# Attention scores from float32r halves on 48 rows a head, two heads at a time in two 64-row tiles

**Profiler page.** How to read it: one execution, slowest core, us unless ns; L and a number is a source line. 1 busy time by engine, 2 the same in 40 slices (tenths; PEclk the granted TensorE clock), 3 DMA queues, 4 the chain that set the end, 5 groups by cost and what they waited for, 6 DMA issues and landing times. The chain is left out here.

```text
span 1066.9 us, 20922 instructions
## 1 busy us (share of the span) xinstructions
PE 850.4 (80%) x5586; PEld 501.1 (47%) x5587; DVE 635.2 (60%) x1062; ACT 533.5 (50%) x1278; POOL 368.9 (35%) x518
## 2 busy tenths in 40 slices
PE   0688803899998999998999999979199999993675
PEld 0577701333433433333343333332088888883564
DVE  4767553867776677765777777750544444441554
ACT  1344500166654756655665766657544544452443
POOL 5544510033321332123212332223035555553555
PEclk9989965599999999999999999998599999997666
DMA  6477828145532554335433555111613322332665
GB/s 183 132 258 251 283 87 126 35 79 101 101 52 53 100 101 63 68 74 101 68 73 63 100 100 85 37 51 51 216 47 100 106 94 94 99 99 95 186 212 172
DMA packets 90590, 117.16 MB, mean 110 GB/s; under 512 B 13968, under 2 KB 67472, under 8 KB 90512
## 3 DMA queue, kind: packets, MB, share of 16 engines
q1 hardware_dynamic: 77328, 84.63, 35.6%
q0 software_dynamic: 8960, 27.34, 7.4%
q10 hardware_dynamic: 4224, 4.19, 1.2%
HBM read 67.42 MB, written 48.30 MB: 108 GB/s over the span
## 5 line engine op out<-in xcount | busy, mean ns | idle before, releaser
L666 ACT ACTIVATE prob<-ps_s 128x512 f32<-128x512 f32 (+3 forms) x768 | 319.6, 502 | 223.3 <-PE ps_s L770 221.4
L686 DVE TENSOR_REDUCE neg_max<-ps_ring 128x1 f32<-128x640 f32 (+6 forms) x352 | 350.3, 1028 | 135.0 <-PE ps_ring L755 132.4
L751 PE MATMUL ps_ring<-k_stack,q_stack 96*128 96x512 bf16 (+3 forms) x768 | 204.2, 345 | 39.0 <-DMA k_stack<-parts_scratch 26.0
L770 PE MATMUL ps_s<-q_stack,k_stack 99*128 99x512 bf16 (+3 forms) x768 | 215.7, 338 | 14.7 <-issue 6.7
L636 POOL TENSOR_SCALAR_AFFINE_SELECT prob<-prob 128x512 f32<-128x512 f32 x128 | 80.7, 636 | 392.2 <-ACT prob L666 390.6
L784 PE MATMUL ps_o<-prob,v_ext 128*32 128x512 f32 (+3 forms) x1536 | 162.0, 502 | 17.9 <-POOL prob L636 17.7
L770 PEld LDWEIGHTS ps_s<-q_stack,k_stack 99*128 99x128 bf16 x768 | 66.1, 98 | 153.3 <-ACT prob L666 118.9
L751 PEld LDWEIGHTS ps_ring<-k_stack,q_stack 96*128 96x128 bf16 x768 | 72.8, 100 | 105.9 <-DVE neg_max L686 31.6
L755 PE MATMUL ps_ring<-mask_b,ident_b 128*128 128x128 bf16 x512 | 109.9, 230 | 0.0
L929 DVE TENSOR_TENSOR sh_lo<-ps_sh,sh_hi 128x256 fp32r<-128x256 f32 x72 | 30.6, 425 | 86.1 <-ACT sh_hi L884 86.1
L906 POOL DMA_INDIRECT y_scratch<-slot_out,slot_in x72 | 71.6, 994 | 27.4 <-issue 23.3
(11 more groups left out here) (147 smaller groups left out, 1353.8 us busy)
## 6 DMA issues: line engine op xcount, KB each, us to landing
parts_scratch<-part SPq DMA_DIRECT2D x96, 128.0 KB, 2.8
q_stack<-parts_scratch SPq DMA_DIRECT2D x96, 128.0 KB
k_stack<-parts_scratch SPq DMA_DIRECT2D x96, 128.0 KB
slots_scratch<-we_raw POOLq DMA_DIRECT2D x8, 1156.5 KB, 7.6
slot_in<-slots_scratch SPq DMA_DIRECT2D x72, 128.5 KB, 2.1
rows<-xn_scratch SPq DMA_DIRECT2D x32, 256.0 KB, 7.9
y_in<-y_scratch SPq DMA_DIRECT2D x32, 256.0 KB, 2.7
attn<-in_x SPq DMA_DIRECT2D x8, 512.0 KB, 4.4
```

The lines of the kernel that those rows point to most:

```text
L666: nc.scalar.activation(prob[:, s % P_SETS, h, :w], ps_s[:, score_bank(s, h), :w], ACT.Exp, scale=SCALE).then_inc(exp_done, 1)
L686: nc.vector.tensor_reduce(neg_max[:, gg % 2, h:h + heads, j], src, AX.X, ALU.max, negate=True).then_inc(ring_free, 1)
L751: nc.tensor.matmul(ps_ring[:, slot, at_:at_ + cw], q, k_stack[:PR, buf, h0 + hh, c:c + cw], start=True, stop=not diagonal)
L770: nc.tensor.matmul(ps_s[:, score_bank(s, h), :w], k_stack[:SR, g % STACKS, h, P * i:P * (i + 1)], q_stack[:SR, g % STACKS, h, first:first ...
```

**Starting point.**

| what | value |
|---|---|
| measured time, median of 3 runs | 1067.78 us (1066.48 to 1070.13) |
| span of the profiled execution | 1066.9 us |
| TensorE matmul busy | 850.4 us (80%) |
| VectorE busy | 635.2 us (60%) |
| ScalarE busy | 533.5 us (50%) |
| GpSimd busy | 368.9 us (35%) |
| TensorE clock granted, 230 to 700 us | 0.99 of full |

**Reference program.**

```python
def reference(x, Wq, bq, Wk, bk, Wv, bv, Wo, bo, Wr, Wg, Wu, Wd):   # x: 4 x 1024 x 256, float32
    xn = layernorm(x)
    q, k, v = heads(xn @ Wq + bq), heads(xn @ Wk + bk), heads(xn @ Wv + bv)   # 16 heads of 16
    scores = where(causal, q @ k.T * 16 ** -0.5, -inf)                         # 1024 x 1024 a head
    attn = (softmax(scores) @ v) merged over heads @ Wo + bo
    top2, sel = top_k(xn @ Wr, 2)                                              # of 8 experts
    moe = sum over the two chosen experts of prob * ((clip(silu(xn @ Wg[e]), -7, 7) * (xn @ Wu[e])) @ Wd[e])
    return x + attn + moe
```

**Change tried.** q and k are split into two float32r halves instead of three bfloat16 parts, one by ScalarE and one by VectorE; GpSimd has no part in it. A stack holds three products of 16 rows (48 rows) a head, with two rows for the maxima, 50 in all. Two heads lie in one stack, at partitions 0 and 64, and the matmuls of the two are issued one behind the other, into different PSUM banks. The causal mask is added by two 64-row, 64-column matmuls a head instead of one of 128 rows and 128 columns. The stacks and the DRAM scratch are float32, and the maxima units are cut at 512 key columns, with a minimum over the two cuts for the later query tiles.

```diff
 
-Q_PARTS = [0, 0, 0, 1, 1, 2]
-K_PARTS = [0, 1, 2, 0, 1, 0]
+Q_PARTS = [0, 0, 1]
+K_PARTS = [0, 1, 0]
 PR = D * len(Q_PARTS)
-SR = PR + 3
+SR = PR + 2
+HALF = P // 2
+PAIRS = HG // 2
...
         def rounds(engine, body):
 
...
+                        for r, half in enumerate((qk_hi, qk_lo)):
                             sp.dma_start(parts_view[r, q, k, par][:, bass.ds(it, 1)],
-                                         part[:, par, r, q, k].rearrange("p (o t) -> p o t", o=1)).then_inc(stored[par], 16)
+                                         half[:, par, q, k].bitcast(F32).rearrange("p (o t) -> p o t", o=1)).then_inc(stored[par], 16)
             rounds(sp, body)
...
                         wait(act, stored[par], PARTS_STORED * it)
-                        nc.scalar.activation(part[:, par, 0, q, k], ps_qk[:, q, k], ACT.Identity,
-                                             bias=m["qk_bias"][:, q, k:k + 1]).then_inc(part0_ready, 1)
-                        if u:
-                            second_part(n, par, u - 1)
-                    second_part(n, par, len(units) - 1)
-
-            def second_part(n, par, u):
-                q, k = units[u]
-                act.wait_ge(rest_ready, 4 * n + u + 1)
-                nc.scalar.activation(part[:, par, 1, q, k], rest[:, par, q, k], ACT.Copy).then_inc(part1_ready, 1)
+                        nc.scalar.activation(qk_hi[:, par, q, k], ps_qk[:, q, k], ACT.Identity,
+                                             bias=m["qk_bias"][:, q, k:k + 1]).then_inc(qk_hi_ready, 1)
...
-                        dve.wait_ge(part0_ready, 4 * n + u + 1)
-                        wait(dve, part2_ready, 4 * (n - 1))
-                        nc.vector.scalar_tensor_tensor(out=rest[:, par, q, k], in0=ps_qk[:, q, k],
-                                                       scalar=m["qk_bias"][:, q, k:k + 1], in1=part[:, par, 0, q, k],
-                                                       op0=ALU.add, op1=ALU.subtract).then_inc(rest_ready, 1)
+                        dve.wait_ge(qk_hi_ready, 4 * n + u + 1)
+                        nc.vector.scalar_tensor_tensor(out=qk_lo[:, par, q, k], in0=ps_qk[:, q, k],
+                                                       scalar=m["qk_bias"][:, q, k:k + 1],
+                                                       in1=qk_hi[:, par, q, k].bitcast(F32),
+                                                       op0=ALU.add, op1=ALU.subtract).then_inc(qk_lo_ready, 1)
...
-                    wait(pool, stored[par], PARTS_STORED * it)
-                    for u, (q, k) in enumerate(units):
-                        wait_alone(pool, part1_ready, 4 * n + u + 1, m["passed"])
-                        nc.gpsimd.tensor_tensor(part[:, par, 2, q, k], rest[:, par, q, k], part[:, par, 1, q, k],
-                                                ALU.subtract).then_inc(part2_ready, 1)
...
-MAX_UNITS = [(j, h, n) for j in range(QT) for n in (4 if j < 2 else 2 if j < 4 else 1,) for h in range(0, HG, n)]
+
+
+def key_width(j, c):
+    return min(SW, P * (j + 1) - SW * c)
+
+
+MAX_UNITS = [(j, c, p, n) for j in range(QT) for c in range(1 if j < QT // 2 else 2)
+             for n in (PAIRS if key_width(j, c) <= SW // 2 else 1,) for p in range(0, PAIRS, n)]
+LAST_UNIT = len(MAX_UNITS) - 1
 AHEAD = 4
 
-ROWS_BEHIND = 16
...
             return SW
-        j, _, heads = MAX_UNITS[r[2]]
-        return (j + 1) * P * heads + P
+        j, c, _, pairs = MAX_UNITS[r[2]]
+        return (key_width(j, c) + P) * pairs
...
-        view = parts_dram.rearrange("r a b (g h d) t -> a r (b g) d h t", g=NG, d=D)
-        LOADS = 16 * 2 * len(Q_PARTS)
+        view = parts_dram.rearrange("r w b (g p a d) t -> w r a (b g) d p t", g=NG, p=PAIRS, a=2)
+        LOADS = 16 * 2 * 2 * len(Q_PARTS)
...
                     for r, part in enumerate(parts):
-                        sp.dma_start(stk[D * r:D * (r + 1), buf], view[which, part, n]).then_inc(loaded[g % 2], 16)
+                        for a in range(2):
+                            at = HALF * a + D * r
+                            sp.dma_start(stk[at:at + D, buf].bitcast(F32), view[which, part, a, n]).then_inc(loaded[g % 2], 16)
 
             def max_rows(k2, g):
 
                 sp.wait_ge(split_ready, k2)
-                for r in range(3):
-                    sp.dma_start(q_stack[PR + r:PR + r + 1, g % STACKS].rearrange("o h (j t) -> o (h j) t", t=P),
-                                 max_part[:, g % 2, r]).then_inc(max_loaded[g % 2], 16)
+                for a in range(2):
+                    for r in range(2):
+                        at, rows_of = HALF * a + PR + r, HG * QT // 2
+                        sp.dma_start(q_stack[at:at + 1, g % STACKS].bitcast(F32).rearrange("o p (j t) -> o (p j) t", t=P),
+                                     max_part[rows_of * a:rows_of * (a + 1), r].bitcast(F32)).then_inc(max_loaded[g % 2], 16)
             def load_rows(n, it, g):
 
...
-                    j, h, heads = MAX_UNITS[u]
-                    w = (j + 1) * P
-                    stride = 1024 // heads if j else P
-                    if heads == 2:
-                        stride = 512
-                    src = ps_ring[:, slot, :heads * stride].rearrange("p (h w) -> p h w", h=heads)[:, :, :w]
-                    nc.vector.tensor_reduce(neg_max[:, gg % 2, h:h + heads, j], src, AX.X, ALU.max,
-                                            negate=True).then_inc(ring_free, 1)
+                    j, c, p0, pairs = MAX_UNITS[u]
+                    w = key_width(j, c)
+                    src = ps_ring[:, slot].rearrange("p (a x) -> p a x", a=2)[:, :, :pairs * w].rearrange(
+                        "p a (r w) -> p a r w", r=pairs)
+                    dst = neg_late[:, gg % 2, :, p0:p0 + pairs, j - QT // 2] if c else neg_max[:, gg % 2, :, p0:p0 + pairs, j]
+                    top = nc.vector.tensor_reduce(dst, src, AX.X, ALU.max, negate=True)
+                    if u == LAST_UNIT:
+                        top.then_inc(reduced, 1)
+                        dve.wait_ge(reduced, n + ahead + 1)
+                        first = neg_max[:, gg % 2, :, :, QT // 2:]
+                        nc.vector.tensor_tensor(first, first, neg_late[:, gg % 2], ALU.min).then_inc(ring_free, 1)
+                    else:
+                        top.then_inc(ring_free, 1)
                 elif kind == "turn":
 
                     src = ps_ring[:HG * QT, slot, :P]
-                    mp, rest = max_part[:, gg % 2], max_rest[:]
-                    before = 4 * (n + ahead)
+                    mp = max_part[:]
+                    before = 2 * (n + ahead)
 
                     nc.vector.tensor_copy(mp[:, 0], src).then_inc(split, 1)
                     dve.wait_ge(split, before + 1)
-                    nc.vector.tensor_tensor(rest, src, mp[:, 0], ALU.subtract).then_inc(split, 1)
+                    nc.vector.tensor_tensor(mp[:, 1], src, mp[:, 0].bitcast(F32), ALU.subtract).then_inc(split, 1)
                     dve.wait_ge(split, before + 2)
-                    nc.vector.tensor_copy(mp[:, 1], rest).then_inc(split, 1)
-                    dve.wait_ge(split, before + 3)
-                    nc.vector.tensor_tensor(mp[:, 2], rest, mp[:, 1], ALU.subtract).then_inc(split, 1)
-                    dve.wait_ge(split, before + 4)
                     dve.sem_inc(split_ready, 1)
                     dve.sem_inc(ring_free, 1)
                 else:
...
-                j, h0, heads = MAX_UNITS[u]
+                j, c, p0, pairs = MAX_UNITS[u]
                 if u == 0:
                     pe.wait_ge(loaded[gg % 2], LOADS * (group_pairs(it, gg) + 1))
-                buf = gg % STACKS
-                stride = P if heads == 4 and j == 0 else 256 if heads == 4 else 512
-                for hh in range(heads):
-                    q = q_stack[:PR, buf, h0 + hh, P * j:P * (j + 1)]
-                    w = (j + 1) * P
-                    for c in range(0, w, SW):
-                        cw = min(SW, w - c)
-                        at_ = hh * stride + c
-                        diagonal = c + cw == w
-                        nc.tensor.matmul(ps_ring[:, slot, at_:at_ + cw], q, k_stack[:PR, buf, h0 + hh, c:c + cw],
-                                         start=True, stop=not diagonal)
-
-                    at_ = hh * stride + w - P
-                    last = nc.tensor.matmul(ps_ring[:, slot, at_:at_ + P], m["ident_b"][:], m["mask_b"][:],
-                                            start=False, stop=True)
+                buf, w = gg % STACKS, key_width(j, c)
+                diagonal = SW * c + w == P * (j + 1)
+                for r in range(pairs):
+                    for a in range(2):
+                        rows_a = slice(HALF * a, HALF * a + PR)
+                        at_ = SW * a + w * r
+                        last = nc.tensor.matmul(ps_ring[:, slot, at_:at_ + w], q_stack[rows_a, buf, p0 + r, P * j:P * (j + 1)],
```

(103 more changed lines are left out.)

9 lines of the change are left out of this document (4 added, 5 removed).

**Estimate beforehand.** TensorE was taken to set the pace in attention, with VectorE (24.3 us a group) and ScalarE (21.0) limiting the gain. From 1067.8 us, 78 saved in attention and 5 in the projection gave 985 us, range 935 to 1040.

**Outcome.** Change in run time: +18.4%.

The changed kernel takes 1264.29 us (median of four runs, 1258.09 to 1273.14) against 1068.48 us before: the ratio is 1.184 (95% interval 1.178 to 1.190), 196 us more where 83 us less was forecast.

A forecast was written before the change was run, and what follows sets the result against it.

The forecast's parts named there:

- About 0.2 us for 512 columns, whatever the rows: Attention's steady chain on TensorE: a 512-column matmul takes about 0.2 us, however many rows it has.
- The tiles do run side by side: Attention's scores and maxima: two 64-row tiles were expected to overlap as the value sums' four column tiles do.
- Scores and maxima were to fall from 14.4 to 7.2 us a group: Attention on TensorE: scores and maxima, 7.2 us each a group, would take about 7.2 us together.
- 29 us a group: Attention: a group would take 29 us instead of about 33.9, saving 16 x 4.9 = 78 us.
- The queue and the pair's common wait: Attention: one in-order queue, and pairs waiting for the previous pair's first exponential, keep part of the gain from the end.
- 5.5 to 7 us freed in a group: Attention: TensorE is freed of 5.5 to 7 us a group by cheaper scores and maxima, masks at 1.6 to 3.5.
- "5 us" in the projection: Projection: 5 us saved, most of it in the tail before the first stack load.
- The way to the other side: Attention: row tiles do not overlap and doubled masks add 1.5 us a group, about 1090 us; chance of slower 0.11.

**Why the prediction was wrong.**

It forecast 985 us and the kernel took 1264. The main cause of the measured outcome is TensorE's clock. The change lets the score, maxima and mask matmuls of attention take 48 to 64 of the array's 128 rows each, two of them side by side, and the clock granted in attention fell from 0.98 to 0.58 of full: most of the time TensorE ran at 1.2 GHz and not at 2.4. A group of four heads went from 34.0 to 48.1 us, which is 212 us over 15 groups, and the projection and first loads gave 17 us back. With zero rows and with filler added (128-row matmuls whose results are overwritten), the same kernel had a clock of 0.96 and a group took 44.9 us: less, with more work.

- **"About 0.2 us for 512 columns, whatever the rows."** This is the step that failed. It was read at the full clock, from matmuls of 96 and 99 rows. But the sum took the full clock for granted with half the rows. The kernel before, with half its rows (48 instead of 96 for the maxima, 51 instead of 99 for the scores) and otherwise the same matmuls, took 1391 us instead of 1068, at a clock of 0.60. With 48 rows of zeros added to it the clock was 0.98 again and a group took 34.0 us, as before. So fewer rows take the clock away in this kernel, and rows that hold zeros keep it. Both runs load the same three parts instead of six, so it is not the loads.
- **The low clock is not a matter of idle time.** With the rows alone halved in the kernel before, TensorE was busy for 816 of 829 us and stayed at 0.60. The Trainium skill's page "TensorE: Matmul & The Clock Gate" (Part 1, "What's actually happening") says that the clock is gated by default and that activity, how busy the engine has been, releases it; under "HAM oscillation" in the same part it warns of idle gaps. By that rule, with busy read as time with a matmul under way, this run would have kept the full clock. It did not, and the measurement decides: the busy share of a profile does not tell whether the full clock is granted.
- **The tiles do run side by side.** That step was right. The two matmuls of a pair start within a few nanoseconds of each other, and a 512-column pair takes 0.43 us at the low clock, the time of one. With the two of a pair on the same tile, and so one after the other, the kernel took 1375 us instead of 1264, at the same clock (0.57), although scores and maxima could still overlap. The Trainium skill's page "TensorEngine Tiling (Array Packing)" ("Key Properties") says that different tiles can work in parallel; the trace agrees. At the low clock this at best makes up for what the clock took: 0.43 us is what two matmuls cost in turn at 2.4 GHz.
- **In the changed kernel rows are not all of it.** Zero rows up to 62 and 64 in each tile, which nearly fill the array while a pair runs, lifted the clock from 0.58 to 0.68 only. That a pair also takes half the time is a likely reason, and is not shown. Two filler matmuls of 128 rows ahead of each of the 20 maxima units of a group (a unit is what fills one PSUM slot) brought it to 0.96, and then a group took 44.9 us against 48.1, though 40 matmuls had been added. That shows the clock as the loss in the changed kernel itself, not only in the kernel before.
- **Scores and maxima were to fall from 14.4 to 7.2 us a group.** That was too much even for the full clock. In the changed kernel's short stretches at the full clock a 512-column scores pair took 0.34 us and the maxima pair behind it 0.24, where two in turn take 0.43: 0.13 and 0.03 us more than their columns. The maxima pair is the cheaper because its weights are loaded while the scores run; behind a filler, where they are loaded only as the pair starts, the same pair took 0.34 as well. A float32r weight load is 182 ns long on record at the least, against 95 ns in bfloat16. That this load is what a scores pair waits for is a reading of the trace.
- **"29 us a group" at the full clock is neither shown nor refuted.** The padded kernel with filler took 44.9 us a group at a clock of 0.96. Without its filler it would take 31.7 us if filler costs only its own 0.66 us a unit, and 28.5 if it also costs the 0.16 us by which the pairs around it were longer. By these estimates the change would have saved 35 to 83 us over 15 groups at the full clock. No run gives this kernel at the full clock without filler.
- **The queue and the pair's common wait** were to leave 4.9 of the 5.5 to 7 us freed in a group, a cost of 0.6 to 2.1 us. With a wait for each score instead of one a pair, and otherwise the same padding and filler, the kernel took 1264 us against 1257: no gain. One pair of scores in five then started more than 0.1 us apart, so some overlap was lost, and the price of the wait alone stays open. The queue was not tested.
- **"5 us" in the projection.** It was 17 us at the first transpose of the maxima, which came at 185.9 us instead of 202.9; the first maxima matmul already started 15 us earlier (162.5 against 177.7).
- **The way to the other side was named wrongly.** The text put it in tiles that do not overlap and in dearer masks, at 1090 us. The masks were cheap: four of them, for two heads, took 0.07 us at the full clock. The clock was not among the risks at all, though the trace before shows it at 0.50 of full from 160 to 195 us, where TensorE first stands idle, until 177.7, and then makes the first maxima, still at 0.50.

**What to carry to other kernels.**

A matmul of few rows costs its columns at the present clock, and may cost the clock as well: read the granted clock beside every sum, and do not take a busy TensorE as a promise of the full clock. Where a tuned kernel runs at 2.4 GHz, halving the rows of its matmuls can double the price of all of them, those included that the change does not touch: here a group went from 34.0 to 55.3 us by the rows alone. In the kernel that ran one head at a time, rows of zeros kept the clock and cost no time in a group (34.0 us), but zeroing them delayed the first loads by 48 us. With two heads side by side they were not enough (0.68).

**What the runs showed of the hardware.**

- The clock stayed at 0.60 with TensorE busy for 98% of the time, and zero rows count as rows: 48 rows of data and 48 of zeros gave 0.98.
- In the changed kernel the clock went up to full for 3 to 10 us about once a group and fell again. Ahead of most rises lay a run of value sums, which take all 128 rows. In the timeline below, where the clock rises at 327.4, 16 of them take 3.07 us, and the next 8 of the same form 1.06 us, a third less each:

```profile
325.03 3.07 PE L802 MATMUL ps_o<-prob,v_ext 128*32 128x512 f32 x16
328.03 0.28 PE L745 MATMUL ps_ring<-ident,neg_max 128*32 128x128 f32 x1
328.24 1.06 PE L802 MATMUL ps_o<-prob,v_ext 128*32 128x512 f32 x8
```

- More added work can cost less time: with two 128-row fillers a pair of scores the changed kernel took 1422 us, with one 1468 us (and 1264 with none).
- Filler costs more than its columns: two 128-row matmuls of 512 columns ahead of a 64-row pair held the array for 0.66 us, where their columns take 0.43, and the pair behind them for 0.34 instead of 0.24.
- A 512-column pair in two 64-row tiles held the array for 0.24 us at the full clock where its weights were loaded ahead, and for 0.34 us where they were not (48 and 62 rows a tile).
